# Relative attention: the fourth transposed tile of a step moved into the next step, far values one step later

### What does this kernel compute?

```python
idx = jnp.arange(s)
dist = jnp.clip(idx[None, :] - idx[:, None], -R, R) + R
pe_k = rel_emb_k[dist]
pe_v = rel_emb_v[dist]
qkv = (x @ W_qkv + b_qkv).reshape(b, s, 3, H, hd)
qkv = jnp.transpose(qkv, (2, 0, 3, 1, 4))
q, k, v = (qkv[0], qkv[1], qkv[2])
q = q / jnp.sqrt(jnp.asarray(hd, x.dtype))
score = jnp.einsum('bhqd,bhkd->bhqk', q, k) + jnp.einsum('bhqd,qkd->bhqk', q, pe_k)
attn = jax.nn.softmax(score, axis=-1)
ctx = jnp.einsum('bhqk,bhkd->bhqd', attn, v) + jnp.einsum('bhqk,qkd->bhqd', attn, pe_v)
ctx = jnp.transpose(ctx, (0, 2, 1, 3)).reshape(b, s, d)
return ctx @ W_out + b_out
```

### What was edited?

The fourth tile of a step (index 3) is no longer turned at the end of its step but in the next step, behind the first pair of relative products and ahead of the second; after the last step it is turned by itself. ScalarE copies it out at the head of the next step, ahead of that step's exponentials. The order of the ring follows. The far values go one step later, and so do the tails.

```diff
-    FAR_LAG = GS
-    TAIL_LAG = STEPS_B + GS
+    FAR_LAG = GS + 1
+    TAIL_LAG = STEPS_B + FAR_LAG
...
         for step in range(ALL_STEPS):
+            if 1 <= step <= NSTEPS:
+                ring.append(("tile", step - 1, 3))
             ring += [("tail", phase, tail_batch(step, phase)) for phase in range(3)
                      if tail_batch(step, phase) is not None]
             if step < NSTEPS:
-                ring += [("tile", step, idx) for idx in range(4)]
+                ring += [("tile", step, idx) for idx in range(3)]
...
                         last.then_inc(scored, 1)
+                        if pair == 0 and s >= 1:
+                            turn(s - 1, 3)
...
                 for s in range(ALL_STEPS):
                     if s < NSTEPS:
                         score(s)
+                    if s == NSTEPS:
+                        turn(s - 1, 3)
                     if FAR_LAG <= s < NSTEPS + FAR_LAG:
                         far_unit(s - FAR_LAG)
...
                     tail(s)
                     if s < NSTEPS:
-                        for idx in range(4):
+                        for idx in range(3):
                             turn(s, idx)
...
                 for s in range(ALL_STEPS):
+                    if 1 <= s <= NSTEPS:
+                        evacuate(s - 1, 3)
                     if s < NSTEPS:
                         exponentials(s, 0)
                         exponentials(s, 1)
...
                         exponentials(s, 2)
                         exponentials(s, 3)
                         evacuate(s, 2)
-                        evacuate(s, 3)
```

### What does the profiler show before the change?

How to read it: one execution, slowest core, us unless ns; L and a number is a source line. 1 busy time by engine, 2 the same in 40 slices (tenths; PEclk the granted TensorE clock), 3 DMA queues, 4 the chain that set the end, 5 groups by cost and what they waited for, 6 DMA issues and landing times. The chain is left out here.

```text
span 1197.7 us, 35597 instructions
## 1 busy us (share of the span) xinstructions
PE 1101.1 (92%) x14750; PEld 563.2 (47%) x14750; DVE 810.1 (68%) x1312; ACT 740.3 (62%) x1464; POOL 340.5 (28%) x667
## 2 busy tenths in 40 slices
PE   6999899999899998899999999999978787899997
PEld 2344443333244443567667766666644334222222
DVE  4897469887534433377777767766726466999995
ACT  5314637887444444567666766766644373899994
POOL 0552203333245234343233324222113421100000
PEclk9999869999899999899999999999999997999999
DMA  5000044120183400600120021001100003511100
GB/s 202 1 0 1 15 145 152 53 57 17 20 170 71 70 1 2 131 8 8 10 19 8 8 19 10 8 8 10 10 5 1 1 13 83 194 49 44 44 17 36
DMA packets 134928, 51.61 MB, mean 43 GB/s; under 512 B 103969, under 2 KB 126513, under 8 KB 134257
## 3 DMA queue, kind: packets, MB, share of 16 engines
q1 hardware_dynamic: 134732, 49.32, 18.1%
q10 hardware_dynamic: 36, 0.02, 0.0%
HBM read 33.09 MB, written 15.81 MB: 41 GB/s over the span
## 5 line engine op out<-in xcount | busy, mean ns | idle before, releaser
L2484 DVE TENSOR_REDUCE re_nmax<-ps 128x1 f32<-128x512 f32 x256 | 158.9, 683 | 93.6 <-PE ps L2290 93.5
L2419 ACT ACTIVATE normed<-ps,re_nmax 128x512 f32<-128x512 f32 x256 | 158.8, 688 | 90.5 <-DVE re_nmax L2484 90.5
L2311 PE MATMUL ps<-const,normed 128*128 128x128 f32 x1024 | 146.9, 283 | 7.5 <-ACT normed L2419 4.7
L1196 DVE TENSOR_REDUCE ga_nmax<-ps 128x2 f32<-128x1024 f32 x128 | 146.9, 1215 | 6.7 <-PE ps L947 6.7
L1100 ACT ACTIVATE ga_pt<-ps 128x512 f32<-128x512 f32 x256 | 139.2, 598 | 15.3 <-PE ps L983 13.8
L2311 PEld LDWEIGHTS ps<-const,normed 128*128 128x128 f32 x1024 | 110.5, 142 | 36.1 <-ACT normed L2419 26.1
L1196 DVE TENSOR_REDUCE da_nmax<-ps 128x2 f32<-128x256 f32 (+3 forms) x128 | 102.9, 821 | 20.2 <-PE ps L958 18.3
L1100 ACT ACTIVATE da_pt<-ps 128x512 f32<-128x512 f32 (+3 forms) x256 | 96.7, 434 | 31.8 <-PE ps L983 28.9
L2425 ACT ACTIVATE re_pT<-ps 128x512 f32<-128x512 f32 x128 | 76.4, 597 | 29.1 <-PE ps L2311 22.6
L1659 DVE TENSOR_TENSOR ex_u<-ps,ex_s 128x512 f32<-128x512 f32 x48 | 32.8, 690 | 90.8 <-PE ps L1494 67.9
L2504 DVE COPY re_pT<-ps 128x512 f32<-128x512 f32 x128 | 82.3, 684 | 10.8 <-PE ps L2311 9.9
(11 more groups left out here) (398 smaller groups left out, 1986.9 us busy)
## 6 DMA issues: line engine op xcount, KB each, us to landing
ex_gates<-gates_scratch SPq DMA_DIRECT2D x4, 2048.0 KB, 16.6
da_qst<-da_stacks SPq DMA_DIRECT2D x32, 96.0 KB, 2.3
da_kst<-da_stacks SPq DMA_DIRECT2D x32, 96.0 KB, 2.3
ga_qst<-ga_stacks SPq DMA_DIRECT2D x32, 96.0 KB
ga_kst<-ga_stacks SPq DMA_DIRECT2D x32, 96.0 KB
da_stacks<-da_qkparts SPq DMA_DIRECT2D x6, 384.0 KB, 3.2
ga_stacks<-ga_qkparts SPq DMA_DIRECT2D x6, 384.0 KB, 2.7
weights<-in_weights SPq DMA_DIRECT2D x1, 2048.0 KB, 10.7
```

The source lines that it names most:

```text
L1196: nc.vector.tensor_reduce(nmax[:, u % 2, :, pr, qt], g.ps[:, 2 * (step % S_GROUPS):2 * (step % S_GROUPS) + 2, 0:keys_of(qt)], AX.X, ALU.ma ...
L2311: last = nc.tensor.transpose(g.ps[:, bank_of("tile", s, idx), bass.ts(kt, 128)], p[:, QUAD_ORDER[idx], bass.ts(kt, 128)], g.c("ident"))
L2419: nc.scalar.activation(p[:, QUAD_ORDER[idx], :], g.ps[:, S_BANK + QUAD_ORDER[idx], :], ACT.Exp, bias=nmax[:, s % 2, idx:idx + 1]).then_inc ...
L2484: nc.vector.tensor_reduce(nmax[:, s % 2, idx:idx + 1], g.ps[:, S_BANK + quad, :], AX.X, ALU.max, negate=True).then_inc(maxed, 1)
```

### What were the times without the change?

| | |
|---|---|
| median of 3 runs | 1195.59 us (1192.88 to 1196.69) |
| span of the profiled execution | 1197.7 us |
| relative attention, first to last transpose of the turns | 497.9 to 869.7 us |
| TensorE busy (matmuls), 640 to 700 us, granted clock | 59.54 of 60 us, 1.00 |
| VectorE, ScalarE busy in the same stretch | 43.82, 42.70 us |
| a step without a tail (score to score, from 721.69 us) | 5.53 us |
| the three steps with a tail (from 700.64, 707.47, 715.02 us) | 6.83, 7.55, 6.67 us |
| idle of TensorE ahead of the far values after the last turns (871.13 us) | 1.18 us, ended by ScalarE |

### Faster or slower?

Slower: a run takes 0.55% more time than it did.

The change made the kernel slower: 1204.37 us as the median of 20 runs (1195.97 to 1209.09), against 1197.10 us of the kernel before in as many (1192.88 to 1203.51). The ratio is 1.0055, with a 95% interval of 1.0037 to 1.0074, some 6.6 us.

A forecast was written before the change was run, and what follows sets the result against it. It took a loop through three engines to close each step, then ScalarE's copy and TensorE's work as new limits; 0.05 us less in some 52 steps (-2.6 us), tails cancelling, gave 1193 us, range 1185 to 1202.

The forecast's parts named there:

- a loop closed each step: Exponentials end at 4.85 us, fourth tile then loads, next score starts at 5.53 us; moving the tile removes it.
- The copy of the moved tile ahead of ScalarE's exponentials: On ScalarE, about 0.6 us; exponentials start near 2.87 instead of 2.37 us, end at 5.35, score at 5.45 us.
- The two gaps that the moved tile brings: In TensorE's loads: 0.21 us after relative products, 0.17 after a turn; two more make a step 5.4 to 5.6 us.
- an ordinary step of 5.48 us: Step without a tail: most of 0.33 us of TensorE waiting paid back, leaving 0.05 us less per step.
- the sum: 0.05 us less in some 52 steps gives -2.6 us; tails about cancel, end largely filled: about 1193 us.
- The three steps of a batch that carry its tail: Twelve tail steps about cancel: the one with sums gets longer (sums some 0.4 us later), two lose a ring wait.
- The prediction's slower case: Both gaps in full, copy pushing exponentials further: 5.64 us a step, +0.11 in 52, 2 us tails and end; slower: 0.21.

The follow-up runs named there:

- the kernel with less code: Changed kernel, with one unread 160-column matmul replacing the second key tile's 16 small near-value matmuls: 1187.42 us, ratio 0.9912 to the kernel before the change.

### Why was the prediction wrong?

The prediction was 1193 us, some 2.6 us below the time before, with 1185 to 1202 us as its range; measured were 1204.4 us, 7.3 us above the kernel before in the same runs. Its steps, one by one:

- That a loop closed each step (the work on 32 queries) was read rightly. The last of its four tiles could only be transposed after the last exponential, and the next scores only came behind it. With the tile moved, TensorE's waits for exponentials ahead of its transposes fell from 11.5 to 2.1 us between 640 and 860 us of the trace.
- The copy of the moved tile ahead of ScalarE's exponentials was forecast to push them from 2.37 to 2.87 us into a step; they moved to 2.65 us, and the next score, ready 5.06 us after the last one, doesn't wait for them. TensorE's own work sets the step.
- The two gaps that the moved tile brings, ahead of it and behind, were forecast as 0.21 and 0.17 us, and are 0.21 and 0.17 us. I expected only part of them to be paid, and an ordinary step of 5.48 us; they were paid in full, and an ordinary step takes 5.57 to 5.62 us, about 0.04 more than before instead of 0.05 less. Other steps gained what was not in the sum: those with half as many near products came to 5.1 to 5.3 us from about 5.4.
- The three steps of a batch that carry its tail (sums, joining, output projection) were taken to cancel. They take about 0.6 us more a batch (6.97, 7.59 and 6.72 us against 6.75, 7.37 and 6.57, measured where 16 small matmuls of a step are replaced by one, so that there are no stops).
- Together these are about nothing instead of -2.6 us: without TensorE's stops the stage is 0.1 to 0.6 us shorter than the old one, with the code as it was and with all of it moved by 24 and by 64 instructions.

The step that failed is the sum: it priced every one of some 52 steps as an ordinary step, and had no term for TensorE waiting for its own code. That is the main cause of the measured outcome. Inside the transposes and near products TensorE stops, with nothing in the profile to wait for, where 256 instructions end, and goes on 1.2 to 1.8 us after the next 16 KB of code has landed (two short stops of the old order, 0.3 us each, 3.1 to 3.2 us after); these stops came to 5.5 us in the old order and to 12.6 us in the new one, 7.1 us more, while the stage from its third score on grew by 6.5 us. Moving the code by 24 or 64 instructions, with the order kept, left the new order's stops at 12.3 and 15.2 us, against 8.5 and 6.4 us of the old order moved likewise. And with 16 small matmuls of a step replaced by one of about the same time, so that an ordinary step has 252 instructions instead of 312, the stops were gone in both, and the new order took 1187.4 us for 1188.1 us of the old. The prediction's slower case, 1203 us, was close to the measured time by the wrong road: it wanted 5.64 us in every step, where nearly all steps without a tail take 5.57 to 5.62 us or less, and a few with a stop 6.0 to 8.0 us.

The sign was there before: between 640 and 860 us the old kernel shows 3.8 us of idle time inside its near products with no releaser, and steps of 6.4 to 6.7 us among those of 5.55.

What isn't settled is why the new order's stops are longer. In the three stops of the changed kernel that I followed, the next packet starts 2.2 to 3.1 us after the present 256 instructions begin, and lands 0.4 to 0.6 us after TensorE has run dry; in two of the old kernel it starts 2.1 to 2.2 us after, and lands 0.3 to 0.6 us ahead of that. That looks as if the moved tile put the packets off, but all stops together, in the three layouts of the code (as it was, with 24 and with 64 instructions more), don't bear it out: their packets start 2.4, 2.4 and 2.7 us after the 256 instructions begin in the new order and 2.1, 2.6 and 2.2 us in the old, on the mean. What differs in every layout is how long these instructions last until the stop: 3.6, 3.7 and 3.6 us in the new order, 4.4, 4.8 and 4.5 us in the old. So at its stops the new order has run through its code faster, while the next code comes about as late. Which part of the new order does that, and what starts a packet, was not found.

### What carries over to other kernels?

Where a step holds some 150 small matmuls, 312 instructions in 5.6 us as here, code can be a resource like a buffer: look for idle time of TensorE with "issue" as its releaser inside one line's instructions, number the instructions, and see whether the gaps lie a fixed number apart. Such gaps don't show in an ordinary step, so compare the lengths of all steps, not one. And a reordering that takes a wait from the dense engine is worth only what the supply of code allows: here it gained next to nothing, while fewer and larger matmuls took the stops out of both orders.

### What did the hardware show?

- TensorE can run out of code. Its 16 KB packets took 0.9 to 1.5 us each, began as a rule 0.3 to 3.2 us after the border of the 256 instructions ahead, and the first instruction of a late packet ran 1.2 to 1.8 us after the landing. The Trainium skill ("Runtime: NRT & Kernel Launch", section "Instruction fetch mechanics") says that such a crossing is mostly hidden, since instructions are issued more slowly than blocks come in. At most of the 74 borders from the stage's third score on the traces agree; at 8 in the old order and 10 in the new they don't, and stops of up to 2.1 us were measured. Most of these stand among the small near matmuls, of which 64 with their loads, 128 instructions, run in 0.7 us.
- Waits that are already satisfied are not free on TensorE: as instructions of their own they began 0.107 us apart. 24 of them lengthened its gap ahead of the stage by 2.06 us, 64 by 6.38 us.
- The same first step of the stage ran at different granted clocks in different executions: in the new order at 0.54, where it took 6.5 us, and in the kernel with less code at 1.00, where it took 4.9 us (the edit acts later). 1.00 is the upper of TensorE's two levels (2.4 GHz); 0.54 is mostly the lower (1.2 GHz). In both TensorE had idled 2.8 us, then 1.1 us, just ahead, so what set the level isn't shown. A stage compared by one profile is better measured from behind such a stretch.
